# Attention with its rotary products read from PSUM on VectorE, its adds on GpSimd, its roots on ScalarE, and the norms of the stage borders inside

### What is the reference?

```python
x = x + 0.5 * L0_ffn(layernorm(x))     # stage F0, first use
x = x + L0_attn(layernorm(x))          # stage AT
x = x + 0.5 * L0_ffn(layernorm(x))     # stage F0, second use
x = x + 0.5 * L1_ffn(layernorm(x))     # stage F1
x = x + L1_attn(layernorm(x))          # stage LA
x = x + 0.5 * L1_ffn(layernorm(x))     # stage F1

def L0_attn(x):                        # 8 heads of 128, 256 tokens, 8 in the batch
    q, k, v = (einsum('bim,mhd->bhid', x, w) for w in (wq, wk, wv))
    q, k = rope(rmsnorm(q)), rope(rmsnorm(k))
    s = einsum('bhid,bhjd->bhij', q * mult, k * mult)      # causal mask, then softmax
    o = einsum('bhij,bhjd->bhid', softmax(s), v)
    return einsum('bhid,hdm->bim', o, wo)
# rmsnorm(x) = x / sqrt(mean(x^2) + 1e-6)
# rope(x): the halves (even, odd) -> (even*cos - odd*sin, even*sin + odd*cos)

def L0_ffn(x):                         # 16 experts of 128, top 2, and a shared unit of 256
    gates = sigmoid(top 2 of x @ router_w)
    return sum of gate * down(silu(gate_part) * up_part) + shared(x)
```

### Which lines change?

In attention the copy of the projection out of PSUM (qn) and the scaling of q on ScalarE go. VectorE multiplies by cosine and by sine (in two halves) straight from the PSUM bank, GpSimd adds the two products and scales q with a broadcast operand, and ScalarE forms the inverse roots as Exp(-0.5 Ln(ss + eps)) with one preloaded table set. The hardware loop is unrolled, with waits on constants. The fold of vo goes into the last chunk of the first F0, and so do the norms of chunks 0 to 2 (chunk 1 was later before); the norm of chunk 3 and, in the last rounds, that of the next stage's chunk 0 go inside attention's rounds, through bank 3. The second F0 begins with its logits, and its `at_done` wait is at the first gates' turn. Within F0 the jobs for other chunks come a few units later.

```diff
 def mr_no(stage, c):
-    return sum(p not in ((1, 3), (3, 3)) for p in PREPS[:PREPS.index((stage, c))])
+    return sum(p != (3, 3) for p in PREPS[:PREPS.index((stage, c))])
...
# f0_tensor
-            rows0(pe, puse, 0, None)
+            b0 = 7 if use == 0 else 3
             if use == 0:
+                rows0(pe, puse, 0, None)
                 pe.wait_ge(s("rw_split"), 1)
-            logits(0, prep_no(puse, 0) + 1)
+            logits(0, prep_no(puse, 0) + 1, b0)
...
                     if c == 0 and i == 1:
+                        if use:
+                            pe.wait_ge(s("at_done"), 1)
                         turn_gates(0)
-                    if ahead and i == 4:
+                    if c >= 2 and i == 2:
+                        rows0(pe, puse + 1, c - 2, ("f0_added", q - 1))
+                    if ahead and i == 6:
                         rows0(pe, puse, c + 1, ("gT_copied", q + 1))
-                    if ahead and i == 7:
+                    if ahead and i == 9:
                         logits(c + 1, prep_no(puse, c + 1) + 1)
-                    if ahead and i == 10:
+                    if ahead and i == 12:
                         turn_gates(c + 1)
...
+                    if use == 0 and not ahead and i == 13:
+                        fold_tensor(pe, 0, ("xT_ready", XT0 + prep_no(puse + 1, c - 1) + 1))
+                    if use == 0 and not ahead and i == 16:
+                        fold_tensor(pe, 1, ("vo_split", 1))
...
+        def at_steps(emit):
+            for k in range(AT_ROUNDS + 3):
+                emit(k, *(r if 0 <= r < AT_ROUNDS else None for r in (k - 3, k - 2, k - 1, k)))
...
+        def fold_tensor(pe, half_, after):
+            if half_ == 0:
+                pe.wait_ge(s("ld_vo"), 32)
+            pe.wait_ge(s(after[0]), after[1])
+            for h in range(HG):
+                hs = slice((half_ * HG + h) * HD, (half_ * HG + h + 1) * HD)
+                last = nc.tensor.matmul(bank(7)[:, h * C:(h + 1) * C], rawvo[:, 0, hs], rawvo[:, 1, hs], start=True, stop=True)
+            last.then_inc(s("vo_psum"), 1)
...
# at_tensor: project
-                    pe.wait_ge(s("qn_ready"), nth(j, QKU, u))
+                if n >= 2:
+                    pe.wait_ge(s("rp_ready"), n - 1)
...
+                    if k == 0 and h == 2:
+                        rows0(pe, puse, NC - 1, None, 3)
+                    if k == AT_ROUNDS + 1 and h == 1:
+                        rows0(pe, puse + 1, 0, ("qkT_ready", AT_ROUNDS * QKU), 3)
...
# at_scalar
-                def copy_out(u):
-                    nc.scalar.activation(qn[:, g, u, :], bank(u % 2), ACT.Copy).then_inc(s("qn_ready"), 1)
-                def scale_q(rnd, t):
-                    for h in range(HG):
-                        last = nc.scalar.activation(qn[:, g, 2 * t, hs], qn[:, g, 2 * t, hs], ACT.Copy,
-                                                    scale=rq[:, ds(j, 1), 2 * t * HG + h])
+            act.preload_act_table_set("natural_log_exp_and_others")
+            def norms(j, t):
+                nc.scalar.activation(rms[:, 2 * t:2 * t + 2, :], ss[:, 2 * t:2 * t + 2, :], ACT.Ln,
+                                     bias=rmseps[:, 0:1]).then_inc(s("rms_ready"), 1)
+                act.wait_ge(s("rms_ready"), n + 1)
+                nc.scalar.activation(rq[:, j, 2 * t * HG:(2 * t + 2) * HG], rms[:, 2 * t:2 * t + 2, :].rearrange("p u h -> p (u h)"),
+                                     ACT.Exp, scale=-0.5).then_inc(s("rq_ready"), 1)
...
# at_vector
-                    nc.vector.tensor_tensor(rpA[:, u % 2, :].rearrange("p (h d) -> p h d", h=HG),
-                                            qn[:, g, u, :].rearrange("p (h d) -> p h d", h=HG), cs,
-                                            ALU.mult).then_inc(s("cos_ready"), 1)
-                    nc.vector.tensor_tensor(qr[:, u, :], rpA[:, u % 2, :], rpB[:, u % 2, :],
-                                            ALU.add).then_inc(s("rot_ready"), 1)
+            def rotation(j, u):
+                dve.wait_ge(s("sq_ready"), n + 1)
+                if n >= 2:
+                    dve.wait_ge(s("rot_ready"), n - 1)
+                nc.vector.tensor_tensor(a, o, cs, ALU.mult)
+                half = HD // 2
+                for k in range(2):
+                    to, of = slice(k * half, (k + 1) * half), slice((1 - k) * half, (2 - k) * half)
+                    last = nc.vector.tensor_tensor(b[:, :, to], o[:, :, of], sn[:, :, to], ALU.mult)
+                last.then_inc(s("rp_ready"), 1)
...
# at_gpsimd
-                    nc.gpsimd.tensor_tensor(rq[:, ds(j, 1), 2 * t * HG:(2 * t + 2) * HG],
-                                            rms[:, 2 * t:2 * t + 2, :].rearrange("p u h -> p (u h)"), neghalf[:, 0:2 * HG],
-                                            ALU.pow).then_inc(s("rq_ready"), 1)
-                    for k in range(2):
-                        last = nc.gpsimd.tensor_tensor(
-                            rpB[:, u % 2, :].rearrange("p (h d) -> p h d", h=HG)[:, :, k * half:(k + 1) * half],
-                            qn[:, g, u, :].rearrange("p (h d) -> p h d", h=HG)[:, :, (1 - k) * half:(2 - k) * half],
-                            sn[:, :, k * half:(k + 1) * half], ALU.mult)
+                nc.gpsimd.tensor_tensor(qr[:, u, :], rpA[:, u % 2, :], rpB[:, u % 2, :], ALU.add).then_inc(s("rot_ready"), 1)
+            def scale_q(j, t):
+                v = qr[:, 2 * t, :].rearrange("p (h d) -> p h d", h=HG)
+                r = rq[:, j, 2 * t * HG:(2 * t + 1) * HG].unsqueeze(2).broadcast_to([P, HG, HD])
+                nc.gpsimd.tensor_tensor(v, v, r, ALU.mult).then_inc(s("qs_ready"), 1)
```

More of the change, by code:

```diff
@@ L453, in rows0, with normalise0, high0, low0 @@
             for k in range(TPC):
-                last = nc.tensor.transpose(bank(7)[:, k * P:(k + 1) * P], xn[:, c * TPC + k, :], ident[:, :])
+                last = nc.tensor.transpose(bank(b)[:, k * P:(k + 1) * P], xn[:, c * TPC + k, :], ident[:, :])
             last.then_inc(s("tp_ready"), 1)
+        def normalise0(act, stage_, c):
+            act.wait_ge(s("mr_ready"), mr_no(stage_, c) + 1)
+            for t in slots(c):
+                last = nc.scalar.activation(xn[:, t, :], x[:, t, :], ACT.Identity, bias=nmr[:, t:t + 1],
+                                            scale=rstd[:, t:t + 1])
+            last.then_inc(s("xn_ready"), 1)
+        def high0(act, stage_, c, b=7):
+            act.wait_ge(s("tp_ready"), prep_no(stage_, c) + 1)
+            nc.scalar.activation(xTh[:, c * CHUNK:(c + 1) * CHUNK], bank(b), ACT.Copy).then_inc(s("xh_ready"), 1)
+        def low0(dve, stage_, c, b=7):
+            dve.wait_ge(s("xh_ready"), prep_no(stage_, c) + 1)
+            cs = slice(c * CHUNK, (c + 1) * CHUNK)
+            nc.vector.tensor_tensor(xTl[:, cs], bank(b), xTh[:, cs], ALU.subtract).then_inc(s("xT_ready"), 1)
+        def begin0(dve, stage_, c):
+            if stage_ == 0:
+                dve.wait_ge(s(f"ld_x{c}"), 16)
+            for t in slots(c):
+                nc.vector.bn_stats(stats[:, t:t + 1, :], x[:, t:t + 1, :]).then_inc(s("stats"), 1)
+        def finish0(dve, stage_, c):
+            moments(dve, prep_no(stage_, c), c)
+        def scale_and_shift(pool, stage_, c):
+            ts = slice(c * TPC, (c + 1) * TPC)
+            wait_apart(pool, s("moments"), prep_no(stage_, c) + 1)
+            nc.gpsimd.tensor_scalar(nmean[:, ts], mv[:, ts, 0], -1.0, None, ALU.mult)
+            inverse_deviation(pool, prep_no(stage_, c), c)
+            pool.wait_ge(s("rstd"), prep_no(stage_, c) + 1)
+            nc.gpsimd.tensor_tensor(nmr[:, ts], nmean[:, ts], rstd[:, ts], ALU.mult).then_inc(s("mr_ready"), 1)
         def f0_tensor(pe, use, puse):
@@ L470, in up @@
                     wait_up_read(pe, n - 2)
+                if use and c == 0 and i == 1:
+                    pe.wait_ge(s("logit0_out"), use * NC + 1)
                 matmul3(pe, bank(2 + r), guh[:, u, us], gul[:, u, us], xTh[:, cs], xTl[:, cs]).then_inc(s("f0_u"), 1)
@@ L491, in logits @@
                     ts = slice((c * TPC + k) * P, (c * TPC + k + 1) * P)
-                    last = matmul3(pe, bank(7)[:, k * E0:(k + 1) * E0], xTh[:, ts], xTl[:, ts], rwh[:, :], rwl[:, :])
+                    last = matmul3(pe, bank(b)[:, k * E0:(k + 1) * E0], xTh[:, ts], xTl[:, ts], rwh[:, :], rwl[:, :])
                 last.then_inc(s("logit0"), 1)
@@ L558, in copy_result @@
                 nc.scalar.activation(outT, bank(5 + q % 2), ACT.Copy).then_inc(s("f0_out"), 1)
[L560 to L569, removed]
             def gate_tanh(c):
@@ L612, in f0_scalar @@
                         copy_gates(0)
+                    if c >= 2 and i == 0:
+                        normalise0(act, puse + 1, c - 2)
+                    if c >= 2 and i == 3:
+                        high0(act, puse + 1, c - 2)
                     if behind_ and i == LAG:
                         copy_result(c - 1)
[L615 to L619, removed]
```

(217 more changed lines are left out.)

298 lines of the change are left out of this document (50 added, 248 removed).

### What does the profiler show before the change?

How to read it: one execution, slowest core, us unless ns; L and a number is a source line. 1 busy time by engine, 2 the same in 40 slices (tenths; PEclk the granted TensorE clock), 3 DMA queues, 4 the chain that set the end, 5 groups by cost and what they waited for, 6 DMA issues and landing times.

```text
span 1038.7 us, 18333 instructions
## 1 busy us (share of the span) xinstructions
PE 863.5 (83%) x5452; PEld 512.1 (49%) x5452; DVE 718.2 (69%) x1578; ACT 640.2 (62%) x1367; POOL 586.5 (56%) x625
## 2 busy tenths in 40 slices
PE   4999998588888888689898826878999999993586
PEld 2444444266666666444444314654555555552364
DVE  4877866578888887477776655944777777785573
ACT  4776665689888997467666633435666655562252
POOL 4766575599999999247566622730323233242263
PEclk9999999799999999899999956998999999996699
DMA  4843322000000000054322100007666676760001
GB/s 143 273 152 105 132 103 82 0 2 1 0 0 0 0 0 1 23 184 143 113 103 95 68 0 2 1 2 193 164 155 171 153 168 169 167 168 1 1 1 42
DMA packets 34867, 85.14 MB, mean 82 GB/s; under 512 B 4262, under 2 KB 21286, under 8 KB 30630
## 3 DMA queue, kind: packets, MB, share of 16 engines
q1 hardware_dynamic: 34796, 84.27, 28.9%
HBM read 78.62 MB, written 5.64 MB: 81 GB/s over the span
## 4 chain that ended last, share of the span: by engine, by line
PE 46%; DVE 15%; issue 14%; POOL 13%; ACT 8%; DMA 1%; DVEq 1%; ACTq 0%; POOLq 0%; SPq 0%
PE psum L1656 15%; POOL arena L1106 5%; PE psum L298 4%; PE psum L299 4%; PE psum L300 4%; PE psum L1645 3%; DVE psum L645 3%; DVE work L650 2%; POOL rq L1092 2%; ACT xn L563 2%; POOL rt L762 2%; PE psum L1256 1%; PE psum L918 1%; POOL rstd L352 1%; PE psum L485 1%
## 5 line engine op out<-in xcount | busy, mean ns | idle before, releaser
L762 POOL TENSOR_TENSOR rt<-work,rt 128x512 f16<-128x512 f32 x144 | 166.9, 1161 | 117.5 <-ACT rt L551 117.3
L1793 ACT ACTIVATE arena<-psum,shiftj 128x512 f32<-128x512 f32 (+31 forms) x272 | 119.3, 494 | 90.5 <-PE psum L1645 89.9
L1656 PE MATMUL psum<-arena,guh 128*128 128x512 f32 (+31 forms) x544 | 169.4, 435 | 2.0 <-DVE arena L1877 1.5
L1656 PEld LDWEIGHTS psum<-arena,guh 128*128 128x128 f32 x544 | 91.9, 191 | 67.5 <-issue 46.7
L645 DVE TENSOR_TENSOR psum<-work,psum 128x512 f32<-128x512 f32 x128 | 88.7, 693 | 51.3 <-ACT work L544 29.0
L544 ACT ACTIVATE work<-psum 128x512 f32<-128x512 f32 x144 | 85.0, 591 | 58.2 <-PE psum L300 57.6
L1106 POOL TENSOR_TENSOR arena<-lent,arena 128x256 f32<-128x256 f32 x128 | 118.6, 946 | 1.7 <-ACT lent L983 1.4
L298 PE MATMUL psum<-xTh,gul 128*128 128x512 f16 (+1 forms) x300 | 116.9, 390 | 0.0
L551 ACT ACTIVATE rt<-work 128x512 f16<-128x512 f32 x144 | 90.0, 625 | 39.6 <-DVE work L650 36.3
L299 PE MATMUL psum<-xTl,guh 128*128 128x512 f16 x288 | 112.3, 390 | 0.0
L300 PE MATMUL psum<-xTh,guh 128*128 128x512 f16 x288 | 111.7, 388 | 0.0
(11 more groups left out here) (252 smaller groups left out, 2108.2 us busy)
## 6 DMA issues: line engine op xcount, KB each, us to landing
atw<-wdr SPq DMA_DIRECT2D x32, 1024.0 KB, 9.0
gbuf<-gdr SPq DMA_DIRECT2D x43, 512.0 KB, 3.7
work<-gdr SPq DMA_DIRECT2D x21, 512.0 KB, 3.8
wdr<-work SPq DMA_DIRECT2D x32, 128.0 KB
arena<-in_L_ffn_gate_up_w SPq DMA_DIRECT2D x4, 512.0 KB, 6.1
x<-in_L_attn_x SPq DMA_DIRECT2D x4, 256.0 KB, 6.1
arena<-in_L_ffn_down_w SPq DMA_DIRECT2D x4, 256.0 KB, 6.7
atw<-in_L_ffn_w SPq DMA_DIRECT2D x1, 1024.0 KB, 5.4
```

What stands on the lines that cost most here:

```text
L762: nc.gpsimd.tensor_tensor(hl[:, n % LAG, :], hT[:, n % 2, :], hh[:, n % LAG, :], ALU.subtract).then_inc(s("f0_hl"), 1)
L1656: last = nc.tensor.matmul(pair(bank(4 + n % GR), lo, hi, len(PAIRS[i])), dxs[:, g // BPC % 2, int(right), g % BPC, jt, :], u, start=(m == ...
L1793: last = nc.scalar.activation(u, pair(bank(n % PR), lo, hi, len(PAIRS[i])), ACT.Relu, bias=shiftj[:, col:col + 1], scale=-1.0 if right els ...
```

### How long did it take before?

| | before |
|---|---|
| time, median of 3 | 1040.69 us |
| the profiled execution's own time | 1040.46 us |
| its span | 1038.7 us |
| PE busy | 863.5 us (83%) |
| DVE busy | 718.2 us (69%) |
| ACT busy | 640.2 us (62%) |
| POOL busy | 586.5 us (56%) |
| sine products of attention (L1106), first to last start | 193.9 to 411.3 us |

### Did it help?

The edit saved 5.5% of the run time.

The changed kernel takes 984.12 us (median of four runs, 982.0 to 985.24) against 1041.5 us beside it; the ratio is 0.9446, 95% interval 0.9424 to 0.9468. The profiled execution took 982.0 us with a span of 980.3 us.

The account below looks back on a forecast made before the run. GpSimd was taken to set the pace of attention's rounds, with TensorE the bound after the change. 1040.7 - 19 (rounds) - 9 (border before) - 10 (border after) = 1002.7 us; predicted 1003, range 988 to 1020 us.

Parts of the forecast that it names:

- The way named to the other side: ScalarE in attention's rounds: four table reloads of over a microsecond each round, ending near 1060 us; chance of slower 0.04.
- The saving in the rounds: Attention's 16 rounds: from about 13.6 to 12.4 us each, 1.2 us times 16, 19 us.
- The 0.4: Attention's rounds: bank exchanges with VectorE and ScalarE not hidden entirely, taking TensorE's 12.0 us a round to 12.4.
- The 12.0: Attention's rounds: TensorE's unchanged work as the new bound, 17.63/20 of 13.6 us, 12.0 us a round.
- The borders: Before attention, earlier normalising and folding saves 9 us; after it, chunk 0's norm and earlier routing save 10 us.
- the moved chunk jobs: Experts' stage: moving the chunk jobs a few units later should do little either way.

### Why was the prediction right in its direction and wrong in its size?

**The main cause.** The gain of 57 us is mostly a change of the engine that binds attention's 16 rounds: from GpSimd at 13.8 us a round to TensorE at 11.2. Between the first and the last transpose of the rounds the traces have 217.2 us before and 171.8 after, 45 of the 58 us by which the span fell. The parts tried apart show it. With the loop unrolled and nothing else the rounds took 216.0 us (ratio of times 1.0005); with the roots on ScalarE as well 197.7 us and ScalarE busy 19.81 of 20 us; with the whole change but the roots on GpSimd 190.7 us and GpSimd at 19.75; with all of it 171.8 us and TensorE at 19.92. In each of them one engine stands at about 99% of its time: GpSimd where it keeps the roots, ScalarE with the roots moved alone, TensorE with everything moved. From the unrolled kernel the roots bring 18 us alone, the rest of the change 25 us alone, and both 44 together, so here neither masks the other.

**What was right.** The prediction read that GpSimd bound the rounds and that TensorE would bind them after. The second is shown by moving TensorE's work alone: four 512-wide matmuls more in a round cost 13 us, four fewer saved 14 us, against 13.8 by their 0.216 us. The way named to the other side, reloads of ScalarE's table between Ln, Exp, Square and Copy, did not happen: after the change ScalarE's record has one table load of 1.28 us ahead of the rounds and none in them.

```profile
177.74 1.28 ACT L981 ACT_TABLE_LOAD   x1
```

The Trainium skill says in "ScalarE: Activation LUTs", section "Table sets: the hidden batching unit", that the set natural_log_exp_and_others holds both Exp and Ln, and that cheap functions, Copy among them, are in every set. The trace agrees, and shows it of Square too.

**The step that failed.** The saving in the rounds was forecast as 19 us and was 45. The step was to take TensorE's cost of a round from its busy share before: 17.63/20 of 13.6 us is 12.0, and with 0.4 on top for exchanges of banks 12.4. The round became 11.2 us. The 0.4 was about right: the changed kernel has one pause of 0.3 us a round, ahead of a head's scores, where their weights wait for ScalarE's copy of the turned tiles. It is the wait that the view of 240 to 320 us, some seven rounds, lists for TensorE's weight load:

```profile
PEld psum L945 <- ACT arena L1016: 4.3, 8, 0.5
```

The 12.0 was wrong: TensorE's work is 10.9 us a round. Two errors lie in it.

One is that a busy share of TensorE includes its pipeline, at both ends of every pause. This is TensorE's timeline of before (start us, duration us, what ended the pause):

```profile
296.46 0.39 PE L929 MATMUL psum<-arena 128*128 128x129 f32 x2
296.69 0.39 PE L930 MATMUL psum<-arena 128*128 128x129 f32 x2
297.62 0.66 PE L910 MATMUL psum<-ident,arena 128*128 128x128 f32 x4 [0.55 <-DVE arena L1051]
298.12 0.38 PE L298 MATMUL psum<-atw,xTl 128*128 128x512 f16 x1
298.34 0.38 PE L299 MATMUL psum<-atw,xTh 128*128 128x512 f16 x1
```

And this of after:

```profile
290.02 0.39 PE L958 MATMUL psum<-arena 128*128 128x129 f32 x2
290.24 0.39 PE L959 MATMUL psum<-arena 128*128 128x129 f32 x2
290.47 0.60 PE L935 MATMUL psum<-ident,arena 128*128 128x128 f32 x4
290.90 0.38 PE L298 MATMUL psum<-atw,xTl 128*128 128x512 f16 x1
291.12 0.38 PE L299 MATMUL psum<-atw,xTh 128*128 128x512 f16 x1
```

A pair of value matmuls holds TensorE for 0.22 us, from start to start, but is shown as 0.39; ahead of a pause the other 0.17 counts as busy. The four transposes take 0.43 us from their start to the next group's when the stream runs, and 0.50 after a pause. A pause with its two ends so counts some 0.2 us of busy time that are not work, and the round before had four or five: a round's 11.9 us by the mean busy share are 1.0 us more than its work. From starts alone a round is 18 matmuls of 0.216 us (3.9), four turns of 0.43 to 0.44 (1.7), and four heads of 0.65 for scores and 0.67 for values (5.3): 10.9 us, which all stood in the trace of before. With the 0.3 us pause that is the 11.2 us measured. The other error is small: the stretch that was read, with 17.63 us, was a high one; the four 20 us stretches from 240 to 320 us have a mean of 17.18. The Trainium skill says in "Perfetto Trace Analysis", section "Identifying the Most-Contended Engine", that matmul occupancy is no good measure of how close TensorE is to its limit. This case agrees, with 12.0 us by occupancy for 10.9 us of work; the reason that the page gives, that pipelined instructions look smaller, is not what was seen here, where pauses made the share larger.

Of the 26 us by which the rounds' saving was forecast too small, some 19 are this cost (12.4 against 11.2 us). Some 4 are the round of before, 13.8 us and not the 13.6 that 217 us divided by 16 give. The last 4 were in no term: while the pipeline fills, the changed kernel's first round takes only 7.8 us and its second 10.7. TensorE has no scores before 197.3 us and no values before 202.2, and with TensorE as the bound less work is a shorter round. TensorE's granted clock was also higher there, 1.00 from 190 to 198 us against 0.74 from 196 to 210 before; the two were not taken apart.

**The borders.** Forecast were 9 us at attention's start and 10 behind it. Measured were 6.3 (7.4 to the first turn, less 1.1 that the work moved into the experts' stage added) and 6.5 (7.6 in the second experts' stage, less 1.1 in attention's tail). The first projection now starts 1.8 us behind the last down projection instead of 10.5, but from there to the first turn it is 11.8 us where it was 10.5: the pipeline of the rounds must still fill, and TensorE waits up to 2.1 us at a time there, with the last chunk's norm in between. At the other end the gates' rows arrive 12.1 us behind attention's last add instead of 19.7, and that 7.6 us is the whole difference of the stage. These two came from the traces; no kernel with one border alone was run, and neither the moved chunk jobs nor the clock's share were taken apart.

**The sum.** 45.4 + 6.3 + 6.5 + 0.2 is 58.4 us; the forecast was 19 + 9 + 10. The rounds gave 26 us more than forecast and the borders 6 us less, so the borders' error hid a part of the other by luck. The larger error is in the cost of the next engine, not in the one that was relieved.

### What carries over to other kernels?

When an engine is relieved, the gain ends at the next engine's cost of a round, so that cost deserves the care: for TensorE add start-to-start spacings from a stretch where it does not wait, and don't multiply a busy share by the old round. Take the round itself from the starts of one instruction several full rounds apart; the whole stretch divided by the number of rounds would give 10.7 us where a full round takes 11.2. Read the work of a round for every engine and compare the four sums; the roots alone, for which ScalarE came next, gave only 18 us where the full set gave 45. And when a product must leave GpSimd for VectorE, let it read PSUM directly: with a copy in SBUF the same change kept only 28 of its 57 us, for VectorE, held up beside GpSimd, became the bound.

### What did the runs show of the hardware?

VectorE's operations with both inputs in SBUF and GpSimd's products hold each other up. In the trace of before, VectorE's add and cosine product took 0.82 and 1.21 us while GpSimd's two sine products took 2.29; the same two took 0.68 and 0.69 us beside GpSimd's power, and one sine product alone 0.72. VectorE, then GpSimd:

```profile
296.75 0.82 DVE L1051 TENSOR_TENSOR arena<-work,arena 128x512 f32<-128x512 f32 x1 [0.99 <-issue]
297.49 1.21 DVE L1042 TENSOR_TENSOR work<-lent,arena 128x512 f32<-128x512 f32 x1
...
299.94 0.68 DVE L1051 TENSOR_TENSOR arena<-work,arena 128x512 f32<-128x512 f32 x1
300.54 0.69 DVE L1042 TENSOR_TENSOR work<-lent,arena 128x512 f32<-128x512 f32 x1
```

```profile
295.94 0.72 POOL L1106 TENSOR_TENSOR arena<-lent,arena 128x256 f32<-128x256 f32 x1
...
297.00 2.29 POOL L1106 TENSOR_TENSOR arena<-lent,arena 128x256 f32<-128x256 f32 x2
...
300.05 2.11 POOL L1092 TENSOR_TENSOR rq<-rms,neghalf 128x8 f32 x1 [0.19 <-ACT lent L974]
```

With VectorE's products read from PSUM, GpSimd's 512-wide adds took between 1263 and 1285 ns, all of them. In the changed kernel with the copies in SBUF put back for VectorE to read, GpSimd's scaling of q went from 1040 to 1462 ns and its mask from 406 to 577. The Trainium skill has this in "SBUF — State Buffer", section "SBUF: two separate sides": the two engines share a port pair under an exclusive lock, and a VectorE operation with two SBUF inputs takes it against a GpSimd operation that reads SBUF. The rows agree. So part of what the change gave GpSimd was not work taken away but waiting: its 256-wide product had a mean of 946 ns before and a lowest time of 717, about 1.8 us over the eight of a round.

A power over 128x8 on GpSimd took 2107 ns in the mean before and 1672 ns in the changed kernel with the roots put back. The two traces show where the difference goes with: before, the first power ran beside VectorE's sum of squares alone and took 1.67 us, and each of the other 31 ran beside one or two VectorE operations with both inputs in SBUF and took 1.94 to 2.21 us. With VectorE's products read from PSUM all 32 took 1667 to 1680 ns. Here VectorE was not held up in turn: its add and product took the 0.68 and 0.69 us of the fence above.
